# Unread products on TensorE in the waits of a four-layer conditioned transformer

### What does this kernel compute?

```python
def _bitlinear(x, w, nw, b=None):
    xn = x * rsqrt(mean(square(x)) + 1e-08) * nw
    y = act_quant(xn) @ weight_quant(w).T
    return y if b is None else y + b
# L0: mx = modulated layernorm of x
i = _bitlinear(mx, wi, ni); f = sigmoid(_bitlinear(mx, wf, nf))
i = silu(i) * (1 - f)
o = _hgrn_scan(i, f)                      # h[t] = f[t] * h[t-1] + i[t]
g = _bitlinear(mx, wg, ng)
o = _rmsnorm(o, gn, 1e-05) * silu(g)
x = x + g_msa * _bitlinear(o, wo, no_)
x = x + g_mlp * _hgrn_mlp(mlp_in, wm1, nm1, wm2, nm2)
# L1 and L3 (L3 with a causal mask), 16 heads
q, k, v = split(modulated_ln(x) @ w_qkv)
x = x + gate_msa * (softmax(q @ k.T * scale) @ v @ w_proj + b_proj)
x = x + gate_mlp * (gelu(modulated_ln(x) @ w_fc1 + b_fc1) @ w_fc2 + b_fc2)
# L2: two gated MLPs of the same kind, with a token mask in the first
```

### What was edited?

A helper `keep_warm` issues products whose result nobody reads: 128 x 128 weights from the bf16 mask tile against 512 bf16 columns, of the ternary weights in the recurrent layer and of the mask tile in the attention layers. They write a PSUM bank that is free at that point and increment no semaphore. They are put in front of waits all along the recurrent layer; in front of the turns and products of both attention layers; and, in the part of the maxima that runs ahead of the scores, behind each maximum's product from the fourth of a unit on in the second layer (two each) and from the fifth on in the causal layer (one each).

```diff
--- before.py
+++ after.py
@@ -241,6 +241,7 @@
         TURNS = [(n, b) for n, _, _ in SEQ for b in range(B) if b or n not in (1, 5)]
         MLP_NO = {n: i for i, n in enumerate(MLPS)}
 
+        START_FILL = (3, 4)
         TURN_BANK, QK_BANKS, V_BANKS = 4, (2, 3, 6, 2), (5, 3)
         RING = (0, 1, 7)
 
@@ -1254,6 +1255,12 @@
             for b in range(B):
                 t_.matmul(bank[4 * b], sel[:, b], cs[:, 2 * D:OUT6], start=True, stop=True).then_inc(sem("pbc_rest"), 1)
 
+            def keep_warm(bk, n, with_tern=True):
+
+                moving = tern[:, 0:512] if with_tern else cmask[:, 0:4].rearrange("p k t -> p (k t)")
+                for _ in range(n):
+                    t_.matmul(bank[bk], cmask[:, 0], moving, start=True, stop=True)
+
             def turn(bk, src, b, done=None):
 
                 for i, t in enumerate(tiles(b)):
@@ -1270,33 +1277,43 @@
                 return last
 
             pe.wait_ge(sem("tern"), len(PARTS))
+            keep_warm(1, 18)
 
             for b in range(B):
                 pe.wait_ge(sem("pbc_copied"), b + 1)
                 for m in range(2):
                     pe.wait_ge(sem("qm_a"), 3 * b + m + 1)
                     turn(4 * b + 2 * m, vq[m], b, "qm_aT")
+                    keep_warm(4 * b + 1, 2)
                 pe.wait_ge(sem("qm_a"), 3 * b + 3)
                 pe.wait_ge(sem("qT_a"), 3 * b + 1)
                 turn(4 * b, vq[2], b, "qm_aT")
+                keep_warm(4 * b + 1, 4)
                 pe.wait_ge(sem("qT_a"), 3 * b + 3)
                 product(4 * b + 1, 0, b, WI)
                 product(4 * b + 3, 1, b, WF)
                 product(4 * b + 2, 2, b, WG).then_inc(sem("y_a"), 1)
+                if b == 0:
+                    keep_warm(5, 4)
             for b in range(B):
                 pe.wait_ge(sem("iv"), b + 1)
                 pe.wait_ge(sem("f"), b + 1)
                 turn(4 * b, vq[0], b)
                 turn(4 * b + 1, mx, b, "ifT")
+                keep_warm(4 * b + 3, (6, 13)[b])
                 pe.wait_ge(sem("scan"), b + 1)
                 for i in range(TB):
                     last = t_.transpose(bank[4 * b + 3][:, i * D:(i + 1) * D], oT[:, b, i * D:(i + 1) * D], ident[:])
                 last.then_inc(sem("o_tok"), 1)
+            keep_warm(0, 22)
             for b in range(B):
                 pe.wait_ge(sem("qm_o"), b + 1)
                 turn(4 * b, vq[1], b, "qm_oT")
+                keep_warm(2, 2)
                 pe.wait_ge(sem("qT_o"), b + 1)
                 product(4 * b + 1, 0, b, WO).then_inc(sem("y_o"), 1)
+                if b == 0:
+                    keep_warm(2, 8)
 
             def hidden_product(t):
 
@@ -1327,6 +1344,7 @@
                                      tern[:, at + c * D:at + (c + 1) * D], start=(c == 0), stop=(c == 3))
                 last.then_inc(sem("h_out"), 1)
 
+            keep_warm(2, 56)
             pe.wait_ge(sem("qm_b"), 1)
             turn(2, xn, 0, "qm_bT")
             hidden_product(0)
@@ -1334,7 +1352,9 @@
             pe.wait_ge(sem("qm_b"), 2)
             turn(6, xn, 1, "qm_bT")
             for t in range(2, B * TB - 1):
+                keep_warm(0, 2)
                 hidden_product(t)
+            keep_warm(0, 16)
             turned_hidden(0)
             hidden_product(B * TB - 1)
 
@@ -1370,6 +1390,7 @@
                 if t == TB:
                     hidden_out(t - 1)
                 turned_hidden(t)
+                keep_warm(7 if t < TB else 3, 2)
                 if t != TB:
                     hidden_out(t - 1)
             turned_hidden(B * TB - 1)
@@ -1396,10 +1417,15 @@
                         attention_turn(n, 0)
                         attention_products(n, 0)
                         attention_values(n, 0)
+                        keep_warm(0, 4, False)
+                    else:
+                        keep_warm(0, 40, False)
                     attention_turn(n, 1)
                     if n != 0:
+                        keep_warm(0, 4, False)
                         attention_products(n, 1)
                         attention_values(n, 1)
+                        keep_warm(0, 8, False)
                     steps = max_steps(causal)
                     ring = 0
                     slots = schedule(len(steps))
@@ -1484,6 +1510,8 @@
                     pe.wait_ge(sem("n_var"), B * n + 2)
                     for x in slots[0]:
                         ring_item(*x)
+                        if x[0] == "max" and x[2] >= START_FILL[a]:
+                            keep_warm(4, 1 + (a == 0), False)
                     pe.wait_ge(sem(f"a{a}_split"), 4)
                     pe.wait_ge(sem(f"a{a}_vs"), 2)
                     def scores(s):
```

### Where does the old version spend its time?

How to read it: one execution, slowest core, us unless ns; L and a number is a source line. 1 busy time by engine, 2 the same in 40 slices (tenths; PEclk the granted TensorE clock), 3 DMA queues, 4 the chain that set the end, 5 groups by cost and what they waited for, 6 DMA issues and landing times.

```text
span 455.4 us, 5826 instructions
## 1 busy us (share of the span) xinstructions
PE 308.4 (68%) x1957; PEld 150.9 (33%) x1958; DVE 307.2 (67%) x791; ACT 240.2 (53%) x422; POOL 125.1 (27%) x221
## 2 busy tenths in 40 slices
PE   0013883642045657699999987888777898899686
PEld 0002831431011432122222231655444444444254
DVE  0688778776958865999999950434578678776230
ACT  3266916556166421257777777434342466656642
POOL 0012102232336230153223004211330344444420
PEclk9999999999999986679999999998986799999899
DMA  7960044000000033300000000000036000000001
GB/s 245 418 252 0 1 94 93 0 0 0 0 1 0 1 88 100 89 5 1 3 3 2 3 2 1 0 1 0 0 105 174 4 4 1 4 5 3 2 0 46
DMA packets 12138, 19.96 MB, mean 44 GB/s; under 512 B 2598, under 2 KB 11050, under 8 KB 11434
## 3 DMA queue, kind: packets, MB, share of 16 engines
q1 hardware_dynamic: 12108, 19.59, 13.7%
HBM read 12.51 MB, written 0.52 MB: 29 GB/s over the span
## 4 chain that ended last, share of the span: by engine, by line
PE 39%; DVE 34%; ACT 11%; POOL 6%; issue 6%; DMA 2%; SPq 1%; DVEq 0%; POOLq 0%; ACTq 0%
DVE nm L954 13%; PE ps L1477 8%; PE ps L1463 6%; PE ps L1548 5%; PE pe L1389 4%; PE pe L1500 2%; POOL rstd L348 2%; PE ps L1436 2%; DVE st L532 2%; ACT scr L1073 2%; DVE xn L542 2%; PE ps L1260 1%; DMA big<-in_wa 1%; PE pe L1226 1%; ACT junk L1065 1%
## 5 line engine op out<-in xcount | busy, mean ns | idle before, releaser
L954 DVE TENSOR_REDUCE nm<-ps 128x1 f32<-128x512 f32 (+2 forms) x224 | 131.7, 645 | 20.2 <-PE ps L1463 19.2
L1186 ACT ACTIVATE scr<-pe 128x1024 f32<-128x1024 f32 (+3 forms) x128 | 105.6, 867 | 65.9 <-PE pe L1500 65.0
L1463 PE MATMUL ps<-big 64*128 64x512 bf16 (+3 forms) x256 | 71.2, 378 | 7.2 <-DVE nm L954 4.5
L1477 PE MATMUL ps<-scr 128*32 128x512 f32 (+3 forms) x512 | 58.8, 531 | 6.3 <-ACT scr L1161 4.8
L348 POOL TENSOR_TENSOR rstd<-var,half 128x4 f32<-128x4 f32 x26 | 28.4, 1096 | 111.4 <-DVE var L537 85.5
L1500 PE MATMUL pe<-big 64*128 64x512 bf16 (+3 forms) x256 | 44.2, 357 | 2.6 <-ACT scr L1186 2.0
L1463 PEld LDWEIGHTS ps<-big 64*128 64x128 bf16 x256 | 20.8, 99 | 54.5 <-DVE nm L954 44.8
L447 POOL TENSOR_SCALAR_AFFINE_SELECT scr<-scr 128x256 f32<-128x256 f32 x64 | 25.7, 407 | 37.7 <-ACT scr L1186 36.3
L435 POOL CAST nm<-nm 128x16 bf16<-128x16 f32 x16 | 3.1, 196 | 88.3 <-DVE nm L954 88.3
L1460 PE MATMUL ps<-cmask 64*128 64x128 bf16 (+1 forms) x192 | 25.3, 257 | 2.9 <-DVE nm L954 1.7
L1389 PE MATMUL pe<-hT,w 128*128 128x512 f32 x48 | 23.8, 620 | 3.5 <-ACT hT L1140 3.5
(11 more groups left out here) (222 smaller groups left out, 579.5 us busy)
## 6 DMA issues: line engine op xcount, KB each, us to landing
big<-tern SPq DMA_DIRECT2D x48, 128.0 KB, 2.4
big<-in_wa SPq DMA_DIRECT2D x1, 2304.0 KB, 12.2
w<-in_w SPq DMA_DIRECT2D x2, 1152.0 KB, 19.4
big<-in_wa SPq DMA_DIRECT2D x1, 1344.0 KB, 5.9
big<-in_w SPq DMA_DIRECT2D x1, 1024.0 KB, 14.1
w<-in_w SPq DMA_DIRECT2D x1, 896.0 KB, 20.0
rowg<-in_rowg SPq DMA_DIRECT2D x1, 832.0 KB, 18.3
row<-in_row SPq DMA_DIRECT2D x1, 640.0 KB, 14.5
```

The costliest lines, as they stand in the source:

```text
L954: v.tensor_reduce(dst, src[:, 0:w * len(hs)].rearrange("p (h w) -> p h w", w=w), AX.X, ALU.max, negate=True).then_inc(sem(f"a{a}_max"), 1)
L1186: s_.activation(P[:, kt % 2, 2 * p:2 * p + 2, q0:S], E[(e - 1) % 2][:, :, q0:S], ACT.Exp, scale=SCALE).then_inc(sem(f"a{a}_p"), 1)
L1463: last = t_.matmul(dst[:, k * wd:(k + 1) * wd], stack_of(a, 0, b, HG * g + h, qt * 128, (qt + 1) * 128), stack_of(a, 1, b, HG * g + h, 0, ...
L1477: last = t_.matmul(bank[6][32 * h:32 * h + 32, q0:S], V[b][:, kt, HG * g + h, :], P[:, kt % 2, h, q0:S], start=(kt == 0), stop=(kt == TB - 1),
```

### How long did it take before?

| quantity | before |
|---|---|
| median of 3 runs | 457.26 us (457.22 to 458.14) |
| the profiled execution's own time | 457.14 us |
| its span | 455.4 us |
| PE (TensorE) busy | 308.4 us (68%), 1957 matmuls |
| DVE (VectorE) busy | 307.2 us (67%) |
| ACT (ScalarE) busy | 240.2 us (53%) |
| POOL (GpSimd) busy | 125.1 us (27%) |
| the chain of waits, by engine | PE 39%, DVE 34%, ACT 11%, POOL 6%, issue 6% |
| the largest line in that chain | DVE L954, the maxima, 13% |
| mean granted clock of TensorE | 0.947 of full speed |

### What happened to the run time?

New time over old: 0.9884, so faster.

| quantity | before | after |
|---|---|---|
| median | 457.68 us (457.22 to 458.14, 4 runs) | 452.48 us (451.56 to 453.52, 4 runs) |
| ratio | | 0.9884, 95% interval 0.9851 to 0.9918 |
| the profiled execution's own time | 457.14 us | 451.56 us |
| its span | 455.4 us | 449.8 us |
| PE busy, matmuls | 308.4 us, 1957 | 347.8 us, 2249 |

The change makes the kernel 5.2 us faster. TensorE is busy 39.4 us longer, the other engines do what they did before.

What follows compares the result with a forecast made beforehand. A single chain through all engines, with TensorE a link at its lower clock, was taken to set the recurrent layer's time. Savings of 4.5 + 1.0 + 1.5 = 7 us gave 450.3 us, range 446 to 455.

Steps and rivals of the forecast that it cites:

- its three terms: Savings of 4.5 us in the recurrent layer, 1.0 us in the second layer's start and 1.5 us in the causal start.
- TensorE at the lower level in the recurrent layer although the clock reads 1.00: Recurrent layer: four fp32 turns take 1.09 and 1.11 us, so TensorE runs at 1.2 GHz despite the recorded 1.00.
- Fills of about 0.22 us that mostly fit their waits: Unread products take about 0.22 us each at the upper level; 56 take about 12.1 us of a 13.0 us wait.
- 4.5 us from the recurrent layer: Recurrent chain, 68 to 160 us: faster turns and products save 4.5 us, allowing for cold gaps and overshooting fills.
- the full 6 us: Recurrent chain: about 14.6 us of TensorE's turns and products would take some 6 us less at the upper level.
- 1.0 us from the start of the second layer: Second layer's attention start: q, k and values save about 2 us, less about 1 us for 40 products overrunning their wait.
- the one on the maxima: Second layer's start, behind q, k and values: VectorE is busy 5.00 of 5.00 us, so faster maxima buy nothing more.
- 1.5 us from the causal start: Causal attention start: VectorE idles 0.9 of 4 us beside a slow TensorE; 1.5 us come back.
- The way to the other side, fills at the low clock: Clock does not rise under fills: 0.43 us each, 56 take 24 us, 40 take 17, kernel near 478 us; slower 0.08.

### Why was the prediction right, and where it was off?

The prediction said 450.3 us, from 446 to 455; measured were 452.48 us, 5.2 us less than before (ratio 0.9884, 0.9851 to 0.9918). The main cause is the one that it named: in the recurrent layer TensorE worked at the lower of its two clock levels, its turns were links of a single chain through all engines, and the unread products (fills) raised the clock; four turns took 0.66 us in place of 1.11 us. With those products alone the kernel took 452.48 us, the same as with all of them; with the attention layers' products alone it took 458.54 us against 458.31 before; and with the recurrent layer's products narrowed to 32 columns, as many instructions but a sixteenth of the work, 458.44 us, with 88.14 us in the recurrent layer's stretch against 88.33 us before and 83.88 us after. That the total came so near is in part luck: of its three terms one had the wrong sign and one was too large, and half of the difference of the profiled pair lies in stretches of which the prediction said nothing.

- **TensorE at the lower level in the recurrent layer although the clock reads 1.00.** Right. Four fp32 turns took 1.09 to 1.12 us before and 0.63 to 0.66 us after; in the kernel with the attention fills alone they took 1.11 us under a recorded clock of 0.50. The Trainium skill, page "TensorE: Matmul & The Clock Gate", section "What's actually happening", says that the clock gate has two states, 1.2 and 2.4 GHz, and that "the default state is throttled, and activity releases the throttle". The traces agree: 0.50 beside 1.11 us without fills, 1.00 beside 0.66 us with them.
- **Fills of about 0.22 us that mostly fit their waits.** Right: 56 took 12.25 us in the wait of 13.0 us, 0.216 us each, and 18 took 5.84 us, the first of them at the low clock; 40 took 8.80 us in a wait of 7.41 us, as forecast too long. The same page of the Trainium skill, section "Back-to-back issue gap", gives N / 2.4 + 2.5 ns for the isolated gap at the upper level, from which 215.8 ns for 512 columns is an estimate, and the trace agrees with its 0.216 us.
- **4.5 us from the recurrent layer.** Right: from its first turn to the first q product of layer two 88.33 us became 83.88 us, 4.45 less, and 83.91 with the recurrent fills alone. As forecast it is not the full 6 us: from 125 to 132 us the clock read 0.50 to 0.53, four turns took 1.11 us, and four fills of 0.43 us lay on the chain.
- **1.0 us from the start of the second layer.** Wrong, with the wrong sign: from the first q product to the second set of turned maxima it took 2.3 us longer (39.39 to 41.69 us). The step that failed is the one on the maxima. It said only that faster ones buy nothing while VectorE is busy 5.00 of 5.00 us, and put at nothing the two fills behind each maximum. A maximum's product with two fills takes TensorE 0.86 us, at the upper clock, where VectorE takes 0.61 us; over 20 such maxima that is (0.86 - 0.61) x 20 = 5 us at most, and 3.3 us came, the 1.0 us expected and the 2.3 us measured. What was counted in front of them was right: from the turn to the end of the last q and k product 6.03 us became 3.97 us, and the 40 fills delayed the turn by 1.06 us (10.56 to 11.62 us behind the first q product), together 1.0 us. With the fills behind the maxima left out the stretch took 39.66 us and the kernel 450.57 us. VectorE was then busy 11.00 of 11 us at a clock of 0.50, but the 1.0 us did not last: the first eight products with v took 1.93 us at that clock in place of 1.07 us.
- **1.5 us from the causal start.** The term was too large: 0.6 us in the profiled pair (47.25 to 46.65 us), 1.3 us with the attention fills alone. Its sign is not safe: in the kernel with the narrow recurrent products and in the one with a single fill behind layer two's first maxima the clock fell there under the same causal fills, and the stretch took 51.27 and 51.71 us.
- **The way to the other side, fills at the low clock.** It did not happen to the change: the 56 took 12.25 us and the 40 took 8.80 us. Fills at the low clock do cost where they occur, though. With one fill behind each of layer two's first maxima in place of two the clock fell in waits of 0.85 and 1.02 us, a maximum with its fill took 1.08 us, and the kernel took 461.1 us, slower than before.

The stretches that the prediction's terms are about add up to 4.45 - 2.30 + 0.60 = 2.75 us, while the profiled pair differs by 5.6 us in span. The other 2.8 us lie elsewhere. 1.15 us come ahead of the first turn, from products in front of the first fill: two of them took 0.69 us after and 1.22 us before. 1.62 us come in the MLPs of the second and third layers, which hold no fill and where the clock fell once in the profiled execution of before and not in that of after. That MLP stretch took 47.5 us in before and in the two kernels with one half of the fills left out, and 45.9 us in the four with fills in both halves. TensorE's timeline shows it in the same four products, first in before and then in after:

```profile
313.51 2.72 PE L1389 MATMUL pe<-hT,w 128*128 128x512 f32 x4
```

```profile
309.39 1.88 PE L1410 MATMUL pe<-hT,w 128*128 128x512 f32 x4
```

Whether fills in both halves make such a fall rarer, or the profiled executions only happened to divide so, is open: each kernel has one profile. It also leaves open how the whole change and the recurrent fills alone come to the same median, since the second lacks the 2.3 us loss in layer two's start; its profiled execution had the long MLP stretch, which would hide 1.6 us of that. And the advantage of 1.9 us of the kernel without fills behind the maxima rests on its stretch in layer two (2.0 us), while the intervals of the two ratios overlap.

### What carries over to other kernels?

Judge TensorE's clock by the duration of one and the same instruction in two places, and fill waits only where TensorE itself is a link of the chain: in a chain of small steps through all engines a raised clock shortens each of TensorE's links, while beside a saturated VectorE it buys nothing for as long as VectorE is the slower of the two. Size each batch of fills against its wait at the upper level, and where TensorE feeds another engine, against the pace of that engine: the product with its fills must not be slower than what consumes it, and that at the lower level too, since the fills lengthen a stretch in which the clock falls all the same. Compare several executions, because a stretch without any edit can differ by 1.6 us by the clock alone.

### What did the runs show of the hardware?

- The granted clock read 1.00 where TensorE ran at half of it: 1.00 from 68 to 79 us of before with four turns at 1.09 us, and 1.00 from 74 to 110 us with the recurrent fills narrowed to 32 columns and four turns at 1.08 to 1.12 us, while the kernel with the attention fills alone reads 0.50 from 95 to 130 us with four turns at 1.11 and 1.12 us. The Trainium skill, page "TensorE: Matmul & The Clock Gate", section "Seeing it yourself", warns that the clock gate's trace events have been observed to be unreliable; here it is so.
- A busy TensorE lost its clock all the same: in the kernel with one fill behind each of layer two's first maxima it was busy 5.33 of 7 us from 175 to 182 us, and it was at the low level from about 180 us to about 197 us although it was busy 10.44 of the 11 us from 182 to 193.
- Executions of one kernel scatter by more than most edits move it: before took 453.58 to 461.46 us over all comparisons, the kernel with narrowed fills 456.38 to 463.07 us in ten runs. The same page of the Trainium skill, section "What's actually happening", tells that one kernel can show 6, 11 or 14 matmuls at the low clock from run to run. The two values of the MLP stretch, 47.5 and 45.9 us, would fit such chance, but no run here tells it from an effect of the fills.
